# Second attention layer: half of the output projection moved from the drain into the head loop, idle TensorE products in the drain

## The diff under test

The turning of the first half moves from step (16, 1) to step (12, 1), the ScalarE pass that takes it from the end of head 16 of the loop to the end of head 12. The four products move from behind the loop to steps (13, 2), (13, 3), (14, 0) and (14, 1), one in each. The two idle products behind them go. Each of the eight steps of loop passes 16 and 17 now makes one idle product of 512 columns, behind the value products of the step (the last two steps have no value products).

```diff
+HALF_AT = ((H - 3, 2), (H - 3, 3), (H - 2, 0), (H - 2, 1))
...
+                def first_half_step(t):
+                    if t == 0:
+                        pe.wait_ge(k.half_taken, 1)
+                    pe.matmul(mbank[1][:, t // 2, t % 2 * D:t % 2 * D + D], k.oT[:, 0, t * P:t * P + P], k.wt[1][:, 3, 0, :],
+                              start=t % 2 == 0, stop=False, skip_group_check=True)
...
-                        if not biased and c < 2:
-                            idle_product(c * NT + j)
-                        if not biased and (c, j) == (H, 1):
+                        if not biased and (c < 2 or c >= H):
+                            idle_product(min(c * NT + j, TILES))
+                        if not biased and (c, j) == (H - AHEAD, 1):
                             turn_first_half()
+                        if not biased and (c, j) in HALF_AT:
+                            first_half_step(HALF_AT.index((c, j)))
...
-                else:
-                    pe.wait_ge(k.half_taken, 1)
-                    for t in range(NT):
-                        pe.matmul(mbank[1][:, t // 2, t % 2 * D:t % 2 * D + D], k.oT[:, 0, t * P:t * P + P], k.wt[1][:, 3, 0, :],
-                                  start=t % 2 == 0, stop=False, skip_group_check=True)
-                    k.fill(pe, mbank[0][:, 1, :], 2)
...
-                    if not biased and c == H:
+                    if not biased and c == H - AHEAD:
                         act.wait_ge(k.half_turned, 1)
                         act.activation(k.oT[:, 0, :], mbank[0][:, 0, :], ACT.Identity, bias=k.bvc(0)).then_inc(k.half_taken, 1)
```

## The program it belongs to

```python
def _L1_xattn_ref(query, key_value, Wq, bq, Wk, bk, Wv, bv, Wo, bo):
    ...                                   # Q, K, V: 4 batches, 16 heads of 16 columns, 512 rows
    scores = jnp.einsum('bhqd,bhkd->bhqk', Q, K) / scale
    weights = jax.nn.softmax(scores, axis=-1)
    attn = jnp.einsum('bhqk,bhkd->bhqd', weights, V)
    attn = attn.transpose(0, 2, 1, 3).reshape(B, SQ, H * Dh)
    return attn @ Wo.T + bo
...
x = x + jnp.tanh(g_xattn[0]) * _L0_xattn_ref(_layernorm(x), ctx_1024, ctx_1024, ...)
x = x + jnp.tanh(g_ffn[0]) * _L0_ffn_ref(_layernorm(x), ...)
x = x + jnp.tanh(g_xattn[1]) * _L1_xattn_ref(_layernorm(x), ctx_1024, ...)
x = x + jnp.tanh(g_ffn[1]) * _L1_ffn_ref(x, ...)
```

## The kernel as it stood

| what | before |
|---|---|
| time, median of 3 runs | 277.51 us |
| time of the profiled execution | 275.64 us |
| its span on the slowest core (core 7) | 273.8 us |
| spans of the other cores | 270.9 to 273.3 us |
| TensorE busy / VectorE busy | 245.2 us (90%) / 211.8 us (77%) |
| ScalarE busy / GpSimd busy | 162.3 us (59%) / 151.5 us (55%) |
| mean granted TensorE clock, core 7 | 0.991 |
| mean granted TensorE clock, all cores | 0.977 to 0.991 |

### Its profile

One profiled execution on the slowest core, in us unless ns is written; L12 is line 12 of the kernel. 1 busy time (PEld: TensorE's weight loads), 2 busy tenths in 40 slices (PEclk: granted clock), 3 DMA queues, 4 the chain that ended last, 5 costly groups with the idle time before them and its releaser, 6 DMA issues. The chain is left out here.

```text
span 273.8 us, 5490 instructions; the slowest of 8 cores (270.9 to 273.8 us)
## 1 busy us (share of the span) xinstructions
PE 245.2 (90%) x2010; PEld 158.6 (58%) x2010; DVE 211.8 (77%) x441; ACT 162.3 (59%) x324; POOL 151.5 (55%) x196
## 2 busy tenths in 40 slices
PE   8599898999999999899899878689999986997894
PEld 3245554667566665567787423245666665644793
DVE  4458587767887999988975778999999999484613
ACT  3377585567665676457993642367777785337420
POOL 5656338466999779218865580267978863100000
PEclk9999999999999999999999999999999998899998
DMA  6779588884765220013300372530000000150001
GB/s 121 251 190 266 202 167 209 175 220 117 174 158 148 84 87 30 2 57 96 79 0 0 117 172 57 144 89 3 3 1 3 3 1 4 44 209 0 0 2 38
DMA packets 18805, 25.52 MB, mean 93 GB/s; under 512 B 2230, under 2 KB 13914, under 8 KB 18650
## 3 DMA queue, kind: packets, MB, share of 16 engines
q1 hardware_dynamic: 17722, 24.77, 34.4%
q10 hardware_dynamic: 1056, 0.39, 0.5%
HBM read 20.12 MB, written 4.98 MB: 92 GB/s over the span
## 5 line engine op out<-in xcount | busy, mean ns | idle before, releaser
L808 ACT ACTIVATE prob<-a_sb 128x512 f32<-128x512 f32 x128 | 74.3, 598 | 42.0 <-PE a_sb L628 24.0
L1118 POOL TENSOR_TENSOR remn<-prob 128x512 f16<-128x512 f32 x57 | 64.9, 1151 | 26.2 <-ACT prob L808 25.6
L914 DVE CUSTOM_DVE_ANT_0 a_mb<-a_mb,a_slabh 128x512 f32<-128x512 f32 x64 | 42.8, 713 | 16.8 <-issue 16.8
L940 DVE TENSOR_TENSOR remn<-prob 128x512 f16<-128x512 f32 x49 | 50.9, 1066 | 0.0
L621 PE MATMUL a_sb<-qs,ks 98*128 98x512 bf16 x128 | 48.5, 379 | 1.8 <-DMA qs<-a_negT 1.1
L604 PE MATMUL a_mb<-ks,qs 96*128 96x512 bf16 x128 | 37.8, 380 | 5.0 <-DVE a_mx L919 4.6
L919 DVE TENSOR_REDUCE a_mx<-a_mb 128x2 f32<-128x1024 f32 x32 | 37.5, 1208 | 1.9 <-PE a_mb L604 1.9
L656 PE MATMUL a_ob<-v,prob 128*128 128x49 bf16 x424 | 35.8, 186 | 3.2 <-DVE remn L940 3.0
L656 PEld LDWEIGHTS a_ob<-v,prob 128*128 128x128 bf16 x424 | 30.4, 98 | 11.0 <-DVE remn L940 5.4
L658 PE MATMUL a_ob<-v,remn 128*128 128x33 bf16 x424 | 34.7, 178 | 0.0
L626 PE MATMUL a_sb<-a_slabh,anti 128*128 128x256 f32 (+1 forms) x64 | 34.6, 540 | 0.0
(11 more groups left out here) (247 smaller groups left out, 467.8 us busy)
## 6 DMA issues: line engine op xcount, KB each, us to landing
a_slabh<-bias_high SPq DMA_DIRECT2D x16, 320.0 KB, 4.8
a_slabl<-bias_low SPq DMA_DIRECT2D x16, 160.0 KB, 5.3
a_work<-in_L_ffn_W SPq DMA_DIRECT2D x8, 256.0 KB, 5.1
wt<-in_L_w SPq DMA_DIRECT2D x7, 256.0 KB, 5.9
key_stacks<-part SPq DMA_DIRECT2D x3, 384.0 KB, 3.0
qs<-query_stacks SPq DMA_DIRECT2D x2, 576.0 KB, 7.4
ks<-key_stacks SPq DMA_DIRECT2D x2, 576.0 KB, 7.9
qs<-in_L_ffn_w SPq DMA_DIRECT2D x1, 1024.0 KB
```

Of the source, the lines that this page charges most:

```text
L808: act.activation(prob[:, d % 2, kt, :], sbank[n % 2][:, :], ACT.Exp).then_inc(exp_done, 1)
L914: ins = dve.tensor_tensor_reduce(out=mbank[step % 2][:, m, :], in0=mbank[step % 2][:, m, :], in1=back, scale=1.0, scalar=LOWEST, op0=ALU.a ...
L940: dve.tensor_tensor(remn[:, d % 2, kt, :], prob[:, d % 2, kt, :], high[:, d % 2, kt, 1::2], ALU.subtract).then_inc(lo_dve, 1)
L1118: pool.tensor_tensor(remn[:, c % 2, kt, :], prob[:, c % 2, kt, :], high[:, c % 2, kt, 1::2], ALU.subtract).then_inc(lo_pool, 1)
```

## On the chip

Change in run time: +1.4%.

The changed kernel took 280.42 us (median of 6 runs, 279.89 to 282.83), the kernel before 277.02 us on the same chip (median of 6, 275.72 to 278.15). The ratio of the mean times is 1.0142, with a 95% interval of 1.0095 to 1.0189: slower by 1.4%; the medians lie 3.4 us apart.

What follows compares the result with a forecast made beforehand. The prediction took TensorE, not VectorE, to set the end of the attention block. Its sum was 277.51 - 1.35 - 0.1 + 0.5 + 0.2 = 276.8 us, between 275.6 and 278.5.

Steps and rivals of the forecast that it cites:

- TensorE set the end of the attention block, and that taking the products off brings up to 1.35 us: End of second attention layer: TensorE, not VectorE, ends the block; without the products the next starts 1.35 us earlier.
- the wait and the transposes make the score tiles some 1.7 us later: Loop step (12, 1): turning waits for the last reduction of maxima; with the transposes, score tiles come about 1.7 us later.
- a slack of 2.2 us absorbs most of this and 0.5 us comes through: Loop end: 2.2 us between last exponential and last remainder absorbs most delay; 0.3 to 0.8 us comes through, 0.5 summed.
- the clock costs 0.2 us, in the expert block: TensorE idle before the expert block may move the clock's fall into that block; 0.2 us of mean cost.
- the forecast's way to a slower kernel: Low stretch moves behind the drain, costing 1.4 us, and the loop's delay comes through with 1.1 us: 278.6 us.
- The idle products of the drain: In the drain: if they keep the clock up, the last value products gain another 0.1 us or so.

## Looking back

### Why the prediction was wrong

The main cause of the 3.4 us: the turning of the first half was put in front of a wait of 1.13 us for VectorE's last reduction of maxima, at loop step (12, 1). The wait delays the score tiles behind it, and the TensorE clock falls to 1.2 GHz behind it, for about 3 us on six cores and 10 us on two. In the profiled execution this made the distance from the end of that reduction to the start of the next block (the expert block) 16.9 to 17.0 us on the six cores and 20.1 on the two, where it had been 15.1 to 15.9. Three runs show it. With the turning alone moved there and the products left behind the loop the kernel took 280.16 us (1.2% over the kernel before). With the turning three steps later, in the next head of the loop, where nothing is waited for, and the products still in the loop, it took 275.95 us (0.4% under). With the wait kept but filled with five idle products it took 278.16 us, and the clock did not fall there. (The kernel before took 276.95 us beside these three.)

Point by point:

- **That TensorE set the end of the attention block, and that taking the products off brings up to 1.35 us: right in kind.** In the changed kernel VectorE's last division ends the block and TensorE stands idle 1.58 us before the next. With the turning one head later the distance from the last maxima to the expert block is 14.6 us on every core, against 15.1 to 15.9 before (median 15.6), a gain of 0.9 us, and 1.0 us in the measured time. The forecast took its 1.35 us from core 7, whose distance was 15.9, near the longest of the eight, and whose products ran at the lower clock (2.99 us). On the two cores of the kernel before that had no low stretch in the drain they took 1.97 us, and only 0.5 us was to be had.
- **That the wait and the transposes make the score tiles some 1.7 us later: right.** The next score tile started 1.76 us behind the start of the reduction (219.91 - 218.15), where it had started together with it, and ScalarE waited 2.2 to 2.9 us in front of the next exponential, where it had waited 0.43 before.
- **That a slack of 2.2 us absorbs most of this and 0.5 us comes through: wrong, the first failed step.** The slack was read at the last tile of the loop, between its exponential and its remainder (what VectorE makes of each exponential before the value products). But the tiles that were made late are the ones right behind the wait, where VectorE had used each exponential nearly at once. VectorE had no gap in that stretch before (4.00 of 4 us busy), and what it lost was not won back: without a fall of the clock, and with the turning at its new place, the last remainder came 12.95 us behind the reduction, with the turning one head later 11.87. With the wait filled, so that only the delay was left, VectorE had gaps of 0.44, 0.37, 0.45 and 0.26 us behind it, and the distance grew by 1.3 us against the later turning (15.93 against 14.62).
- **That the clock costs 0.2 us, in the expert block: wrong, and the larger miss.** The forecast looked for a fall in the expert block, from the idle time that the change adds in the drain, and did not see that its own wait of 1.1 us was a new idle gap in the loop. The delay of 1.3 us and a fall of 1.0 us (short) or 4.2 us (long) stand where the sum had 0.5 and 0.2. Of the 4.2 us some 2.6 come from the four moved products, which stand in the long low stretch: with the turning moved alone, a stretch of the same length left the last remainder at 14.1 us behind the reduction, with the products in the loop it came at 16.7. The time is that of the slowest core, so two cores with the long stretch are enough.
- **That a low stretch may move behind the drain (the forecast's way to a slower kernel, outside its sum): it does, and is smaller than the 1.4 us that was put on it.** From the expert block's start to the end of the kernel all eight cores took 37.6 us before. In the changed kernel five took 38.5 or 38.6, each with a low stretch there: 0.9 to 1.0 us. With the turning moved alone and the four products still filling TensorE's wait behind the loop, all eight took 37.6 us.
- **The idle products of the drain** (one in each step of loop passes 16 and 17) were given a gain of 0.1 us. In the drain itself no core of the changed kernel is low, and on two a low stretch begins within 1.2 us of the start of the next block; without these products one begins on all eight, in the drain or within 1.2 us of that start. But they delay the last value products by 0.65 us where the loop is late: without them the distance is 16.3 instead of 16.95 us. Where the loop is on time nearly nothing is lost: with the later turning the last head is taken out 0.54 us behind the last remainder (234.79 - 234.25), with no idle products 0.47 us.

On the lower level the rows show 0.50 and never a level between the two, other than as a mean over a window in which it changes. The Trainium skill, TensorE: Matmul & The Clock Gate, Part 1: The HAM clock gate, says that this gate has two levels and that how busy the engine has recently been sets which one is granted. The trace agrees on the levels, and filling the same wait with products, which kept the clock at 1.00 on all eight cores, agrees with the second. But core 0 of the changed kernel was recorded busy for 8.00 of 8 us while its clock stood at 0.50, and two cores of the kernel before fell behind a stretch whose longest idle gap was under 0.3 us.

What stays open: why some cores stayed low for 7 to 10 us and most for about 3. It is not the moved products, as three cores had the longer stretch with the turning moved alone. What goes with it is the moment of the fall. On the five cores with the longer stretch, in two kernels, the clock fell 0.6 to 0.8 us behind the start of the turning's transposes; on the 15 cores with the short one, in three kernels, between 0.3 us ahead of that start and 0.4 us behind it. No run here sets this moment by itself, so it is not shown to be the cause.

### What to carry to other kernels

When work is moved into an earlier phase, look first at what it waits for there, and put it behind the point where that wait is over; here one head later turned +3.4 us into -1.0 us. Slack has to be read at the tiles right behind the new wait on the engine that bounds the stretch, not at the end of the stretch. If a wait on TensorE can't be avoided, fill it with idle products: with the wait filled the kernel took 1.2 us more than the kernel before, with it empty 3.4 us. And work that costs nothing at full clock can cost much when it stands where the clock is low.

### What the runs showed of the hardware

- A single idle gap of 1.12 or 1.13 us in a loop that kept TensorE busy (3.86 of 4 us on core 0 of the changed kernel just ahead of it) was followed by the 1.2 GHz level on 20 of the 21 cores that had it (three kernels, one execution each). On the three cores where the same wait was 0.28 us, and on all eight where it was filled, the clock stayed at 2.4 GHz there. Such a gap is not needed for a fall: two cores of the kernel before fell at the same place in the loop with no idle gap of over 0.28 us in the 3 us ahead.
- The low stretch can outlast the gap by far: 10 us on two cores of the changed kernel, with TensorE recorded busy for all of 220 to 228 us on one of them. In it a step of the loop with one of the moved products took 1.75 us, at full clock 0.94 us.
